# A four-layer kernel on one core: attention without loops, a head loaded during the build, and the last stages joined

### Which function is being tuned?

```python
x = x + layernorm(differential_attention(layernorm(x)))    # 8 heads, two softmaxes each
x = x + layernorm(ternary_ffn(layernorm(x)))               # 128 -> 512 -> 128, gelu
x = x + layernorm(angular_attention(layernorm(x)))         # 512 keys, (1 - arccos(s)/pi)**9
x = x + layernorm(experts(layernorm(x)))                   # 32 experts, top 8 of 2 of 4 groups, shared part

# differential_attention, per batch and head (D = 8, 2D = 16)
attn = softmax(q @ k.T)                # for each of the two halves of a head, 2048 x 2048
w = attn[0] - lam * attn[1]
o = norm(w @ v) * ln_g + ln_b
# experts: for each of 32 experts and 2 shared slices
h = silu(x @ wg.T) * (x @ wu.T)        # 64 rows an expert
out += weight_of_token * (h @ wd.T)
```

### What does the change do?

- TensorE's and ScalarE's attention steps are written out one after the other, with no loop. The order of scores and values on TensorE is as before; the four parts of the totals now follow the values of their step, where they followed the second group of scores. The totals are written into the bank of the sums that were copied out.
- The rows of the first head (keys, queries, values) are loaded by the build block as soon as its chunks are stored; the weights of later layers are loaded by the attention block.
- VectorE's weight preparation is cut into seven pieces, each between two half units of batch 1.
- The routing, expert and last blocks are one block. The experts start when the first half of the tokens is routed; the second half's routing stands between VectorE's expert operations. Means, variances and the final additions are made chunk by chunk, and each chunk is stored when it is done.
- The down product of every fourth expert, f32 before, is now split into f16 parts like the others, and the low part of all of them is computed by GpSimd, where VectorE did it.

```diff
+WIDTHS = [2] * 32
+WIDE = 2
+BUFS = 2
 RING = 8
+LAG = 3
...
-                sp.dma_start(w.wo[:], a["wo"]).then_inc(w_loaded, 16)
...
+                    if c == NC // B - 1:
+                        for r in range(2):
+                            sp.wait_ge(q_stored[r], 16 * NC // (2 * B))
+                            sp.wait_ge(k_stored[r], 16 * NC // (2 * B))
+                        load_k(sp, 0, 0, 0)
+                    if c == NC // B:
+                        sp.wait_ge(qts_zero, 1)
+                        sp.wait_ge(pads_set, 16 * 3)
+                        load_q_rows(sp, 0, 0, 0)
+                        load_q_shift(sp, 0, 0, 0, q_in[0])
+                    if c == NC // B + 1:
+                        sp.wait_ge(vts_set, 1)
+                        sp.wait_ge(v_copied, NC // B)
+                        load_v(sp, 0, 0, 0)
+                    if c == NC // B + 2:
+                        load_q_rows(sp, 0, 0, 1)
+                        load_q_shift(sp, 0, 0, 1, q_in[1])
...
+                load_head(0, 1, 1, 0)
+                sp.dma_start(w.wo[:], a["wo"]).then_inc(w_loaded, 16)
...
-                LAG, T, SUPER, LAST = 2, 7, 4 * GP, B * NU // 4 - 1
-
-                def step(m, y, more=True):
-                    if more or y < SUPER:
-                        scores(m, 2 * y)
-                    if y >= LAG:
-                        values(m, y - LAG)
-                    if more or y < SUPER:
-                        scores(m, 2 * y + 1)
-                    for r, first in ((0, 11), (1, 19)):
-                        k, part = (y - first) // GP, (y - first) % GP
-                        if y >= first and part < 4 and (more or k < 4):
-                            totals(m, k, r, part)
+                def values_and_totals(v):
+                    if v < HALVES * KP:
+                        values(v)
+                    half, part = (v - KP - 1) // KP, (v - KP - 1) % KP
+                    if half >= 0 and part < 4:
+                        totals(half, part)
 
                 pe.wait_ge(from_one, 1)
-                for y in range(T):
-                    step(0, y)
-                with pe.Fori(0, LAST) as m:
-                    for y in range(T, SUPER + T):
-                        step(m, y)
-                for y in range(T, SUPER + LAG):
-                    step(LAST, y, more=False)
-                for part in range(4):
-                    totals(LAST, 3, 1, part)
+                v = 0
+                for n in range(B * NU * GROUPS_U):
+                    scores(n)
+                    while group_of(4 * v + 3)[0] <= n - LAG:
+                        values_and_totals(v)
+                        v += 1
+                while v < HALVES * KP + 5:
...
-                with act.Fori(0, B * NU) as U:
-                    for x in range(G):
-                        exps(U, x)
+                for n in range(B * NU * GROUPS_U):
+                    exps(n)
...
-                for b in range(B):
-                    if b == 1:
-                        weights()
...
+                block_of(1, 0, 0, 0)
+                key_norms()
+                block_of(1, 0, 0, 1)
+                mean_sizes()
+                block_of(1, 0, 1, 0)
+                output_means()
+                block_of(1, 0, 1, 1)
+                query_means()
+                block_of(1, 1, 0, 0)
+                up_signs()
+                block_of(1, 1, 0, 1)
+                down_signs()
+                block_of(1, 1, 1, 0)
+                scaled_keys()
+                block_of(1, 1, 1, 1)
...
-        similar_and_gate(nc, a, sem, xs, o_n, ident, w, y, v2, hv, r2, slot, xT, squares, x_h, w_dram)
-        experts(nc, a, sem, xs, ident, w, y, st, wd, halves, g_scale, h_scale, f_scale, x_h, w_dram)
-        finish(nc, sem, xs, w, y, st, out)
-
-
-def project_and_feed(nc, a, sem, xs, o_n, ident, w, y, v2, hv, r2, slot, xT, squares, wd, halves,
+        similar_and_experts(nc, a, sem, xs, o_n, ident, w, y, st, v2, hv, r2, slot, xT, squares, halves,
+                            g_scale, h_scale, f_scale, x_h, w_dram, out)
...
-                if i == 2:
-                    ch(dve.tensor_scalar(wd_flat, wd_flat, w_scale[:, 2:3], None, ALU.mult))
...
+            for c in range(HC):
                 by_expert(c)
+            for j in range(NJ):
+                c, e = j // EALL, j % EALL
+                high, low = (x_h[:, i, c * CH:(c + 1) * CH] for i in range(2))
+                if j >= 2:
+                    pe.wait_ge(silu_done, j - 1)
+                elif j == 0:
+                    pe.wait_ge(y3_done, NC)
+                    pe.wait_ge(low_done, NC)
+                gated(ps_g[j % 2], wg_h, e, high, low).then_inc(g_ready, 1)
+                if j >= 2:
+                    pe.wait_ge(h_done, j - 1)
+                gated(ps_u[j % 2], wu_h, e, high, low).then_inc(u_ready, 1)
+                if j >= LATE:
+                    down(j - LATE)
+                if c and e == 5:
+                    turned_f(c - 1)
...
+                if j == 2:
+                    choices(1)
+                if j == 4:
+                    largest()
+                if j == 6:
+                    others()
+                if j == 8:
+                    group_sums()
...
+                if c and e == 9:
+                    statistics(c - 1)
+                if c and e == 10:
+                    means(c - 1)
+                if c and e == 11:
+                    variances(c - 1)
+                if c and e == 13:
+                    shift(c - 1)
+                if c and e >= 15:
+                    add(c - 1, e - 15)
...
+            for j in range(NJ):
+                c, e = j // EALL, j % EALL
+                pool.wait_ge(hh_done, j + 1)
+                pool.tensor_tensor(hl[:, j % HR, :], hT[:, j % HR, :], hh[:, j % HR, :], ALU.subtract).then_inc(hl_done, 1)
+                if c and e == 11:
+                    root(c - 1)
+                if c and e == 13:
+                    shifted_x(c - 1)
...
-        def whole(j):
-
-            return j % EALL % 4 == 3
...
-                if whole(j):
-                    pe.wait_ge(h_done, j + 1)
-                    pe.matmul(ps_f[c % 2][:], wd[:, e, :], hT[:, j % HR, :], start=(e == 0), stop=(e == EP)) \
-                        .then_inc(down_done, 1)
-                else:
-                    pe.wait_ge(low_done, splits(j) + 1)
-                    product(ps_f[c % 2][:], wd_h, e, hh[:, splits(j) % 2, :], hl[:, splits(j) % 2, :],
-                            start=(e == 0), stop=(e == EP)).then_inc(down_done, 1)
...
-            for t in range(NT):
-                last = pool.tensor_scalar(xs[:, t, :], xs[:, t, :], w.m0[:, t:t + 1], 1.0, ALU.add, ALU.mult)
...
-            pool.tensor_tensor(rstd, var, w.mhalf[:], ALU.pow).then_inc(rooted, 1)
...
-                last = act.activation(xs[:, t, :], xs[:, t, :], ACT.Identity, bias=tmp[:, t:t + 1], scale=1.0)
```

More of the change, by code:

```diff
@@ L550, in attention_layer @@
             carried = sem("carried")
+            restored = sem("restored")
+            shift_rows_in = sem("shift_rows_in")
             LOADS = 16 * 12
@@ L650, in attention_layer, with group_of, load_head @@
             NU = 2 * H
-            G = 32
-            GP = G // 2
+            GROUPS_U = len(WIDTHS)
+            FIRST = [sum(WIDTHS[:g]) for g in range(GROUPS_U)]
+            HALVES = B * NU * 2
             KP = KT // 2
-            NCH = 9
+            NCH = 8
             Q_LOADS, K_LOADS, V_LOADS = 16 * 8, 16 * 6, 16 * 4
+            def group_of(block):
+                unit, block = block // 64, block % 64
+                g = max(g for g in range(GROUPS_U) if FIRST[g] <= block)
+                return unit * GROUPS_U + g, block - FIRST[g]
             @block.sync
             def _(sp):
+                def load_head(b, h, hp, used):
+                    sp.wait_ge(q_free[0], ONE + 2 * used + hp)
+                    load_q_rows(sp, b, h, 0)
+                    load_q_shift(sp, b, h, 0, q_in[0])
+                    sp.wait_ge(k_free[hp], ONE + used)
+                    load_k(sp, b, h, hp)
+                    sp.wait_ge(v_free[hp], ONE + used)
+                    load_v(sp, b, h, hp)
+                    sp.wait_ge(q_free[1], ONE + 2 * used + hp)
+                    load_q_rows(sp, b, h, 1)
+                    load_q_shift(sp, b, h, 1, q_in[1])
                 for r in range(2):
@@ new lines, in _ @@
+                sp.dma_start(raw(0).rearrange("p k n -> p (k n)"), a["up"]).then_inc(w_loaded, 16)
+                for i, n in enumerate(("down", "kw", "qw")):
+                    sp.dma_start(raw(KF * (i + 1)), a[n]).then_inc(w_loaded, 16)
+                with sp.Fori(1, H // 2) as hh:
+                    for hp in range(2):
+                        load_head(0, 2 * hh + hp, hp, hh)
+                with sp.Fori(0, H // 2) as hh:
+                    for hp in range(2):
+                        load_head(1, 2 * hh + hp, hp, hh + H // 2)
```

(160 more changed lines are left out.)

565 lines of the change are left out of this document (234 added, 331 removed).

### What did one profiled run look like?

The page is one execution under the profiler, slowest core; times in us unless marked ns, Lnnn a source line. Parts: engine busy times, 40 slices in busy tenths (PEclk is TensorE's granted clock), DMA queues, the critical chain, the costliest instruction groups (busy, mean ns, idle before and its releaser), DMA issues. The chain is left out here.

```text
span 1797.1 us, 27008 instructions
## 1 busy us (share of the span) xinstructions
PE 1469.0 (82%) x9075; PEld 541.2 (30%) x9075; DVE 734.0 (41%) x1865; ACT 1379.3 (77%) x1565; POOL 296.0 (16%) x338
## 2 busy tenths in 40 slices
PE   5459999999999979989999999566364637999994
PEld 3212222222222212222222222344133623444441
DVE  5401111111111131111111111376765676899896
ACT  2359999999989969999899999365389724555554
POOL 6400000000000000000000000366552512000001
PEclk8779999999999989999999999698677758999997
DMA  3410000000000000000000000100000008565541
GB/s 87 134 35 22 17 6 22 17 13 15 21 18 5 23 13 10 22 18 8 20 17 15 13 22 1 75 1 1 0 0 0 1 7 160 127 127 128 121 94 47
DMA packets 75726, 66.74 MB, mean 37 GB/s; under 512 B 38070, under 2 KB 53174, under 8 KB 75222
## 3 DMA queue, kind: packets, MB, share of 16 engines
q1 hardware_dynamic: 74892, 64.78, 15.1%
q10 hardware_dynamic: 720, 0.30, 0.1%
HBM read 53.62 MB, written 9.31 MB: 35 GB/s over the span
## 5 line engine op out<-in xcount | busy, mean ns | idle before, releaser
L789 ACT ACTIVATE prob<-ps_s 128x1024 f32<-128x1024 f32 x1024 | 976.3, 1023 | 64.3 <-PE ps_s L716 54.0
L733 PE MATMUL ps_o<-prob,vts 128*32 128x512 f32 x4096 | 554.7, 614 | 0.1
L716 PE MATMUL ps_s<-qts,kts 64*128 64x512 bf16 x2048 | 402.6, 392 | 82.5 <-ACT prob L789 31.5
L716 PEld LDWEIGHTS ps_s<-qts,kts 64*128 64x128 bf16 x2048 | 97.5, 93 | 604.1 <-ACT prob L789 531.9
L813 DVE RECIPROCAL rec<-ps_t 128x8 f32<-128x8 f32 x64 | 13.3, 208 | 602.8 <-PE ps_t L750 602.8
L906 POOL TENSOR_TENSOR ors<-ovar,minus_half 128x4 f32<-128x4 f32 x64 | 64.6, 1010 | 979.7 <-DVE ovar L833 979.7
L1978 ACT ACTIVATE silu<-p_g,g_scale 128x512 f32<-128x512 f32 x136 | 93.4, 686 | 109.5 <-PE p_g L1909 109.5
L733 PEld LDWEIGHTS ps_o<-prob,vts 128*32 128x32 f32 x4096 | 81.1, 108 | 123.2 <-issue 122.1
L750 PE MATMUL ps_t<-sel_sb,stack 128*128 128x34 f32 x512 | 104.9, 289 | 10.6 <-DVE stack L805 10.6
L2010 DVE TENSOR_TENSOR sw<-silu,wb 128x512 f32<-128x512 f32 x128 | 88.1, 688 | 39.0 <-ACT silu L1978 22.6
L805 DVE COPY stack<-ps_o 128x512 f32<-128x512 f32 x64 | 44.3, 692 | 140.6 <-PE ps_o L733 140.0
(11 more groups left out here) (301 smaller groups left out, 1646.1 us busy)
## 6 DMA issues: line engine op xcount, KB each, us to landing
wb<-w_by_expert SPq DMA_DIRECT2D x64, 512.0 KB, 8.1
q_by_part<-q_parts SPq DMA_DIRECT2D x8, 384.0 KB, 2.6
k_by_part<-k_parts SPq DMA_DIRECT2D x8, 384.0 KB, 2.6
qts<-q_by_part SPq DMA_DIRECT2D x64, 48.0 KB
kts<-k_by_part SPq DMA_DIRECT2D x32, 96.0 KB
xs<-in_x SPq DMA_DIRECT2D x8, 256.0 KB, 6.6
qts<-q_by_part SPq DMA_DIRECT2D x64, 32.0 KB
kts<-k_by_part SPq DMA_DIRECT2D x32, 64.0 KB
```

The source lines that it names most:

```text
L716: last = pe.matmul(ps_s[:, 2 * (x % 2) + i, :], kts[rows, hp, kt * P:(kt + 1) * P], qts[rows, qp, r * 512:(r + 1) * 512], start=True, stop ...
L733: mm = pe.matmul(ps_o[VW * j:VW * (j + 1), r, :], vts[:, hp, kt, :], prob[:, 2 * slot + j // 2, 512 * i:512 * (i + 1)], start=(kp == 0), s ...
L789: act.activation(prob[:, x % RING, :], ps_s[:, 2 * (x % 2):2 * (x % 2) + 2, :].rearrange("p a n -> p (a n)"), ACT.Exp).then_inc(exp_done[x ...
```

### How fast was the old version?

| | |
|---|---|
| time before, median of 3 (lowest to highest) | 1800.15 us (1797.87 to 1800.58) |
| the profiled execution's own time, and its span | 1798.86 us, 1797.1 us |
| TensorE matmul, busy | 1469.0 us (82%) |
| ScalarE, busy | 1379.3 us (77%) |
| VectorE, busy | 734.0 us (41%) |
| GpSimd, busy | 296.0 us (16%) |
| first and last start of the attention's exponentials | 106.3 us and 1128.8 us |
| exponentials, 128x1024: count, mean of one, idle before them | 1024, 1023 ns, 64.3 us |
| first matmul of the experts, start of the last | 1485.80 us, 1770.36 us |
| TensorE in the experts, 1550 to 1750 us | 200 us busy of 200, granted clock 1.00 |
| the 128x512 f32 matmuls `p_f<-hT,wd`, x64 in two passes each | 32.7 us busy |
| VectorE, its two 128x512 operations an expert | 688 ns and 746 ns |

### What did the forecast say?

The prediction took ScalarE to set attention's pace, with TensorE nearly as full there and full in the experts. Its sum was 1800 - 18 - 33 - 19 + 3 - 7 - 12 = 1714 us, range 1698 to 1742.

### What happened to the run time?

New time over old: 0.9824, so faster.

The kernel with the change takes 1766.81 us (median of 4 runs, 1765.73 to 1767.90) against 1799.01 us (median of 4). The ratio is 0.9824, with a 95% interval of 0.9807 to 0.9841: it is faster by 32 us, where 86 us had been forecast. The profiled execution has a span of 1764.3 us, against 1797.1.

A forecast was written before the change was run, and what follows sets the result against it.

The forecast's parts named there:

- The start: Before the first exponential: the wait with the first head in place and the weight loads in the build go, 18 us off.
- Attention: Attention's exponentials: written-out code removes the breaks at loop turns and the weight preparation wait, 33 us off.
- the 4 us left for them: Allowance in attention for fitting seven weight preparation pieces, up to 3.5 us each, between half units 15.4 us long.
- Experts earlier: Start of the experts: their first matmul need not wait once the first half is turned, 19 us off.
- Experts themselves: Expert matmuls: 32 f32 down products split into three passes save 7 us; second-half routing beside them costs perhaps 3 back.
- GpSimd as a danger: Experts: GpSimd could run past TensorE's 1.94 us an expert when VectorE works beside it, costing tens of us.
- The end: After the last expert matmul began: finishing one chunk takes about 14 us instead of 26, 12 us off.
- The strongest way to the other side: Attention: written-out TensorE instructions fetched too slowly, 4 us lost in each of 32 units, 1842 us; slower overall given 0.04.

### Why was the prediction wrong?

The forecast was 1714 us, in a range of 1698 to 1742; the time was 1766.81 us. The direction was right, the size was not. Five terms made the sum.

**The start, 18 us off: measured 15.5.** The first exponential came at 90.75 us instead of 106.26, because the first head's rows lay ready. That mechanism was right; the 2.5 us more that the weight loads were to give did not show.

**Attention, 33 us off: measured 2.3.** This is the step that failed, and the main cause of the outcome. The forecast took the unbroken pace of the kernel before, 0.963 us an exponential, and said that the written-out code would keep it once the breaks at the loop's turns and at the weight preparation were gone. The breaks did go: the loops written out alone made the kernel before 1774.2 us instead of 1798.3. And the seven pieces of the weight preparation fitted, with one half unit of 17.2 us that the next made good; the 4 us left for them were not needed. But the pace was not kept. A half unit of 16 exponentials took 15.94 us instead of 15.41, and 64 of them gave 34 us back. Two details of the rewritten code did it. The totals' matmuls were moved from behind the second group of scores to a place between the values and those scores, where ScalarE, with only two score buffers, runs dry while TensorE does them: putting only this order back took the changed kernel from 1766.8 to 1734.0 us. And each exponential now waits for the release of its buffer, where every other one did: that wait costs 0.12 us a half unit alone and 0.24 with the other order; taking it out with the order left as changed gave 1750.1 us. With both undone the half unit was 15.41 us again, the exponentials spanned 985.8 us, as the forecast had reckoned, and the kernel took 1731.0 us. I had seen the new place of the totals, since the description of the change names it, but did not price it. The profile had what was needed: from 200 to 600 us TensorE was busy for 375.8 us of 400 and ScalarE for 383.5, so that no order of work is free.

**Experts earlier, 19 us off: measured 19.7.** They start 3.5 us after the first half is turned, instead of 23.2.

**Experts themselves, 4 us off (7 for the down products, less 3 for the routing): measured 17.1 more.** This is the second step that failed. The saving is there: before, the distance between two experts was 1.94 us, and about 2.15 at each one with an f32 down product; after, the plain distance is 1.94 throughout. But the forecast used the durations of VectorE's operations from a stage in which GpSimd stood still. After the change GpSimd works 1.2 us in each 1.94, and VectorE's operations with two inputs in SBUF last longer beside it: the multiplication by the routed weights takes 774 ns on average instead of 688, and operations on 4 elements take up to 1.1 us instead of 0.16. In the steady chunks this lands where means, variances and additions were put between the experts (34.9 us a chunk), and in the first two where the routing was put (48.3 and 37.3 us, against 41.8 and 34.3 before). With GpSimd's operation cut to 32 of its 512 columns, the steady chunks took 33.5 us and the stage, from its first Silu to its last, 16.4 us less. The second chunk still took 35.6 us, 2.1 more than a steady one: this part, where the routing ends, is VectorE's added work itself, for which 3 us had been allowed. The forecast named GpSimd as a danger, but as an engine that would be late itself. It was in time but for 1.7 us of TensorE's waits in all; it made VectorE late, for which TensorE waited 23.9 us, 9.9 of them at the start of the experts. The Trainium skill, page "SBUF — State Buffer", section "Who interferes with whom", says that a VectorE instruction with two SBUF inputs contends with a GpSimd instruction that reads SBUF, and that one with at most one SBUF input does not, outside the 2-port performance modes. This case's traces agree on both: 774 against 694 ns with GpSimd's operation cut short for the first kind, 750 against 751 ns for the operation that reads one input from PSUM.

**The end, 12 us off: measured 14.1.** Normalising and storing one chunk takes 12.6 us from the last matmul's start, instead of 26.7 for all.

So three terms held within 3 us. Attention missed by 31 us and the experts by 21 us, and those two make up 52 of the 53 us between forecast and time. The strongest way to the other side that the forecast named, instructions of written-out code arriving too slowly, did not happen: the half unit of the loops and of the same steps written out are both 15.41 us.

### What carries over to other kernels?

- Where a rewrite removes breaks, compare the steady period as well, to the hundredth: here 0.5 us in a period of 16 gave 34 of the 37 us of saved breaks back. With two buffers between two engines that are both nearly full, work that nobody waits for goes behind the work that the other engine needs next.
- When work moves to GpSimd, price it for VectorE too: list the VectorE operations with two inputs in SBUF, and allow for each of them, however small, lasting as long as the GpSimd operation beside it. Look at those with one input in SBUF too: here some of them were slowed, 596 ns against 418.
- A chain of small operations placed between the steps of a full pipeline is cheap only while each is small; here 0.16 us became 1.1 us.

### What did the runs show of the hardware that was not expected?

- A second wait on an exponential whose condition is already met is not free on ScalarE: about 508 of them cost 7.7 us in the trace (the exponentials spanned 993.5 us with and 985.8 us without), some 15 ns each. In the times it is within the spread.
- Written-out code of 6.5 matmuls an exponential ran at the loop's pace to 0.01 us in each half unit. Six of the seven turns of TensorE's loop had cost 2.5 to 5 us of ScalarE's time each, and the last one nothing.
- Between attention and the experts the traces differ by up to 6.5 us though nothing is changed there (338.8 us from VectorE's last copy of sums to the first Silu in the changed kernel, 332.3 with both details undone). Why was not found, and each is the trace of a single execution, where the times of one kernel spread by some 8 us. It makes times of this kernel a weaker guide to a change of a few us than the period in the trace.
